# Linear attention: the 64-row remainders of queries and keys, and the block-diagonal feature products, on lower and upper array rows by turns

### Which function is being tuned?

```python
def _performer_relu_attention(q, k, v, projection):       # projection is 64 x 16
    data_normalizer = 1.0 / jnp.sqrt(jnp.sqrt(jnp.asarray(d, q.dtype)))
    qp = jax.nn.relu(jnp.einsum('bhnd,md->bhnm', q * data_normalizer, projection)) + KERNEL_EPS
    kp = jax.nn.relu(jnp.einsum('bhnd,md->bhnm', k * data_normalizer, projection)) + KERNEL_EPS
    k_sum = kp.sum(axis=2)
    d_inv = 1.0 / jnp.einsum('bhnm,bhm->bhn', qp, k_sum)
    context = jnp.einsum('bhnm,bhnd->bhmd', kp, v)
    out = jnp.einsum('bhnm,bhmd->bhnd', qp, context) * d_inv[..., None]
    return out
...
h = h + _L1_attn_ref(_layernorm(h, axis=-1), L1_attn_w_qkv, L1_attn_b_qkv, L1_attn_w_proj, L1_attn_b_proj, L1_attn_projection)
```

### What does the change do?

The second contraction pass of c_qk takes only the 64 rows that hold data: for queries on the lower half of the array, for keys on the upper half, each writing a bank of its own. For that the weights are loaded into the matching half, and GpSimd copies the 64 remainder rows of the input to partitions 64 to 127 for each batch (c_upper). In c_qp and c_kp a product takes the 64 rows that hold its blocks. c_qp issues its first four products as lower and upper by turns into both banks, and its last two, which have only lower rows, after them. c_kp issues for each half of the tokens lower, upper, lower, with 256 columns each; the copy of the two lower ones is one VectorE instruction of 512 columns, that of the upper one has 256. Before each half, TensorE now waits once for both banks.

```diff
@@ -390,8 +390,10 @@
                         sp.dma_start(b_bd[0:E0, :], d[name]).then_inc(loaded[k], 16)
                     elif name == "c_qk":
                         for i in (0, 1):
-                            sp.dma_start(w["c_qk"][:, :, i, 0:C],
-                                         d[name][:, :, i * C:(i + 1) * C]).then_inc(loaded[k], 16)
+                            sp.dma_start(w["c_qk"][:, 0, i, 0:C],
+                                         d[name][:, 0, i * C:(i + 1) * C]).then_inc(loaded[k], 16)
+                            sp.dma_start(w["c_qk"][64 * i:64 * i + 64, 1, i, 0:C],
+                                         d[name][0:64, 1, i * C:(i + 1) * C]).then_inc(loaded[k], 16)
                     elif name in ("b_g", "b_u"):
                         sp.dma_start(w[name][:], d[name][:, 0, :]).then_inc(loaded[k], 16)
                         rest = d[name][0:64, 1, :].rearrange("q (j o c) -> q j o c", o=2, c=128)
@@ -506,7 +508,18 @@
                 pool.tensor_copy(xU[64:128, p, :], xT[0:64, p, 1, :]).then_inc(xu_set[m], 1)
                 pool.wait_ge(xu_set[m], b + 1)
 
+            def c_upper(b, p):
+
+                pool.wait_ge(xt_set[2], b + 1)
+                ge(pool, cq_ps, b - 1)
+                pool.tensor_tensor(carrier[0:1, 3:4], carrier[0:1, 2:3], carrier[0:1, 2:3], ALU.add)
+                pool.tensor_copy(xU[64:128, p, :], xT[0:64, p, 1, :]).then_inc(xu_set[2], 1)
+                pool.wait_ge(xu_set[2], b + 1)
+
             for m in (0, 1):
+                if m == 1:
+                    batches(pool, lambda b, p, first, last: c_upper(b, p))
+
                 def body(b, p, first, last, m=m):
                     if first:
                         upper(m, 0, 0)
@@ -800,9 +813,16 @@
                 ge(pe, cq_set, 4 * b)
                 for i in (0, 1):
                     for tile in (0, 1):
-                        ins = two_k(bank[1 + i][:, tile * N:(tile + 1) * N],
-                                    lambda t: w["c_qk"][:, t, i, 128 * tile:128 * tile + 128],
-                                    lambda t: xT[:, p, t, :])
+                        pe.matmul(bank[1 + i][:, tile * N:(tile + 1) * N], w["c_qk"][:, 0, i, 128 * tile:128 * tile + 128],
+                                  xT[:, p, 0, :], start=tile == 0, stop=False, skip_group_check=True)
+                pe.wait_ge(xu_set[2], b + 1)
+                for tile in (0, 1):
+                    for i in (0, 1):
+                        rows = slice(64 * i, 64 * i + 64)
+                        x = xT[rows, p, 1, :] if i == 0 else xU[rows, p, :]
+                        ins = pe.matmul(bank[1 + i][:, tile * N:(tile + 1) * N],
+                                        w["c_qk"][rows, 1, i, 128 * tile:128 * tile + 128], x,
+                                        start=False, stop=True, skip_group_check=True)
                 ins.then_inc(cq_ps, 1)
 
             def c_v(b, p):
@@ -814,24 +834,32 @@
             def c_qp(b, p):
 
                 pe.wait_ge(cq_set, 4 * b + 4)
-                for u in range(3):
-                    ge(pe, f_set, 7 * b + u - 1)
-                    for i in (0, 1):
-                        pair = 2 * u + i
-                        tile, t = pair // 4, pair % 4
-                        ins = pe.matmul(feat_bank(p, u)[:, i * N:(i + 1) * N], bd[:, t, :],
-                                        qT[:, p, 0, tile, :], start=True, stop=True)
-                    ins.then_inc(f_ps, 1)
+                ge(pe, f_set, 7 * b)
+                for i in (0, 1):
+                    for u in (0, 1):
+                        rows = slice(64 * u, 64 * u + 64)
+                        ins = pe.matmul(feat_bank(p, u)[:, i * N:(i + 1) * N], bd[rows, 2 * u + i, :],
+                                        qT[rows, p, 0, 0, :], start=True, stop=True)
+                        if i == 1:
+                            ins.then_inc(f_ps, 1)
+                ge(pe, f_set, 7 * b + 1)
+                for i in (0, 1):
+                    ins = pe.matmul(feat_bank(p, 2)[:, i * N:(i + 1) * N], bd[0:64, i, :],
+                                    qT[0:64, p, 0, 1, :], start=True, stop=True)
+                ins.then_inc(f_ps, 1)
 
             def c_kp(b, p):
 
                 for half in (0, 1):
-                    for tile, n in ((0, 4), (1, 2)):
-                        u = 3 + 2 * half + tile
-                        ge(pe, f_set, 7 * b + u - 1)
-                        pe.matmul(feat_bank(p, u)[0:P, 0:n * 128],
-                                  qT[:, p, 1, tile, half * P:half * P + P],
-                                  bd[:, 0:n, :], start=True, stop=True).then_inc(f_ps, 1)
+                    low, high = 3 + 2 * half, 4 + 2 * half
+                    ge(pe, f_set, 7 * b + high - 1)
+                    pe.matmul(feat_bank(p, low)[0:P, 0:256], qT[0:64, p, 1, 0, half * P:half * P + P],
+                              bd[0:64, 0:2, :], start=True, stop=True)
+                    high_ins = pe.matmul(feat_bank(p, high)[0:P, 0:256], qT[64:128, p, 1, 0, half * P:half * P + P],
+                                         bd[64:128, 2:4, :], start=True, stop=True)
+                    pe.matmul(feat_bank(p, low)[0:P, 256:512], qT[0:64, p, 1, 1, half * P:half * P + P],
+                              bd[0:64, 0:2, :], start=True, stop=True).then_inc(f_ps, 1)
+                    high_ins.then_inc(fh_ps, 1)
 
             def c_ctx(b, p):
                 pe.wait_ge(f_set, 7 * b + 7)
@@ -1081,7 +1109,8 @@
 
             def c_qk(b, p):
                 sc.wait_ge(cq_ps, b + 1)
-                ge(sc, f_ps, 7 * (b - 1))
+                ge(sc, f_ps, 5 * (b - 1))
+                ge(sc, fh_ps, 2 * (b - 1))
                 for i in (0, 1):
                     for tile in (0, 1):
                         sc.activation(qT[:, p, i, tile, :],
@@ -1568,7 +1597,7 @@
 
             def c_features(b, p):
                 for u in range(3):
-                    dv.wait_ge(f_ps, 7 * b + u + 1)
+                    dv.wait_ge(f_ps, 5 * b + u + 1)
                     if u == 0:
                         ge(dv, co_ps, b)
                     feature(qp[:, 2 * u:2 * u + 2, :].rearrange("q i n -> q (i n)"),
@@ -1576,10 +1605,12 @@
 
             def c_kfeatures(b, p):
                 for half in (0, 1):
-                    for tile, at, n in ((0, 0, 512), (1, 512, 256)):
-                        u = 3 + 2 * half + tile
-                        dv.wait_ge(f_ps, 7 * b + u + 1)
-                        feature(kp[:, half, at:at + n], feat_bank(p, u)[0:P, 0:n]).then_inc(f_set, 1)
+                    u = 3 + 2 * half
+                    dv.wait_ge(f_ps, 5 * b + 4 + half)
+                    feature(kp[:, half, :].rearrange("p (c x) -> p c x", x=256)[:, 0::2, :],
+                            feat_bank(p, u)[0:P, 0:512].rearrange("p (c x) -> p c x", x=256)).then_inc(f_set, 1)
+                    dv.wait_ge(fh_ps, 2 * b + half + 1)
+                    feature(kp[:, half, 256:512], feat_bank(p, u + 1)[0:P, 0:256]).then_inc(f_set, 1)
 
             def c_context(b, p):
```

More of the change, by code:

```diff
@@ L338, in build @@
         up_ps = [sem("up_ps0"), sem("up_ps1")]
-        xu_set = [sem("xu_set0"), sem("xu_set1")]
+        xu_set = [sem("xu_set0"), sem("xu_set1"), sem("xu_set2")]
         glu_set, u_set, gc_set = sem("glu_set"), sem("u_set"), sem("gc_set")
@@ L349, in build @@
         cv_ps, cv_set = sem("cv_ps"), sem("cv_set")
-        f_ps, f_set = sem("f_ps"), sem("f_set")
+        f_ps, fh_ps, f_set = sem("f_ps"), sem("fh_ps"), sem("f_set")
         ctx_ps, ctx_set = sem("ctx_ps"), sem("ctx_set")
@@ L364, in build @@
         n_loads["tok"] += 32
-        n_loads["c"] += 16
+        n_loads["c"] += 48
         n_loads["b"] += 64
```

### What did one profiled run look like?

How to read it: one execution, slowest core, us unless ns; L and a number is a source line. 1 busy time by engine, 2 the same in 40 slices (tenths; PEclk the granted TensorE clock), 3 DMA queues, 4 the chain that set the end, 5 groups by cost and what they waited for, 6 DMA issues and landing times. The chain is left out here.

```text
span 2834.0 us, 41038 instructions
## 1 busy us (share of the span) xinstructions
PE 2251.7 (79%) x11650; PEld 1893.4 (67%) x11650; DVE 1809.2 (64%) x6540; ACT 1347.3 (48%) x3978; POOL 742.2 (26%) x929
## 2 busy tenths in 40 slices
PE   7656676666666666666469999999999899999999
PEld 3446565556556555655457777777888678888888
DVE  3378888888888878898756666664444333433333
ACT  1587687776767767777322232321111122222222
POOL 0144344343444534443402212210000011111110
PEclk9877676776767666776559999999999899999999
DMA  4000000000000000000020000000000000000000
GB/s 107 1 1 1 2 1 1 1 1 1 1 1 1 1 1 1 1 1 1 1 68 1 1 0 0 0 1 1 0 0 0 1 4 7 6 6 6 6 6 9
DMA packets 8941, 17.45 MB, mean 6 GB/s; under 512 B 1910, under 2 KB 7772, under 8 KB 8284
## 3 DMA queue, kind: packets, MB, share of 16 engines
q1 hardware_dynamic: 5920, 12.28, 1.6%
q10 hardware_dynamic: 2848, 3.46, 0.4%
HBM read 12.27 MB, written 3.07 MB: 5 GB/s over the span
## 5 line engine op out<-in xcount | busy, mean ns | idle before, releaser
L967 ACT ACTIVATE late<-arena,late 125x250 bf16<-125x250 f32 x1152 | 562.9, 498 | 133.6 <-DVE late L1282 133.6
L624 PE MATMUL bank<-w_ident,late 125*125 125x125 f32 x768 | 200.6, 406 | 388.2 <-DVE late L1389 387.5
L624 PEld LDWEIGHTS bank<-w_ident,late 125*125 125x125 f32 x768 | 153.9, 281 | 407.4 <-DVE late L1389 404.9
L1511 DVE TENSOR_TENSOR pair<-pair,arena 128x500 f32<-128x500 f32 x192 | 172.7, 905 | 354.8 <-PE bank L758 297.8
L461 POOL TENSOR_SCALAR pair<-arena,late 125x250 bf16<-125x250 f32 x384 | 370.1, 978 | 0.0
L638 PEld LDWEIGHTS bank<-vaug,late 125*125 125x125 f32 x1536 | 265.1, 251 | 99.4 <-ACT late L977 85.1
L604 PE MATMUL bank<-late 128*125 128x251 f32 x768 | 296.5, 529 | 21.5 <-POOL late L441 18.1
L638 PE MATMUL bank<-vaug,late 125*125 125x17 f32 x1536 | 253.6, 302 | 58.1 <-ACT late L977 58.0
L758 PE MATMUL bank<-late,pair 128*125 128x192 f32 x1536 | 274.8, 332 | 0.0
L758 PEld LDWEIGHTS bank<-late,pair 128*125 128x125 f32 x1536 | 246.6, 187 | 30.5 <-issue 21.9
L1062 ACT ACTIVATE pair<-bank 128x500 f32<-128x500 f32 x192 | 104.0, 585 | 293.6 <-PE bank L736 282.4
(11 more groups left out here) (173 smaller groups left out, 4786.1 us busy)
## 6 DMA issues: line engine op xcount, KB each, us to landing
out_h<-osb ACTq DMA_DIRECT2D x16, 187.5 KB
late<-in_d SPq DMA_DIRECT2D x1, 2304.0 KB, 13.6
arena<-in_frames SPq DMA_DIRECT2D x1, 1562.5 KB
late<-in_d SPq DMA_DIRECT2D x1, 1536.0 KB, 6.6
w_b_d<-in_b_d SPq DMA_DIRECT2D x1, 1152.0 KB
w_a_qk<-in_a_qk SPq DMA_DIRECT2D x1, 768.0 KB
w_b_g<-in_b_g SPq DMA_DIRECT2D x1, 768.0 KB
w_b_u<-in_b_u SPq DMA_DIRECT2D x1, 768.0 KB
```

The costliest lines, as they stand in the source:

```text
L624: ins = pe.transpose(bank[4][0:P, kh * N + half * P:kh * N + half * P + P], p_sb[:, s % 2, half, kh * P:kh * P + P], ident[0:P, 0:P])
L967: ins = sc.activation(junk[:, t, :], s_sb[:, ub, t, 0:N], ACT.Sign, bias=thr[:, (n_par(u) + k + 1) % 2, k, t:t + 1], scale=-1.0, accum_out ...
L1511: dv.tensor_tensor(hid[:, s % 2, :, :], gl[:, s % 2, :, :], c, ALU.mult).then_inc(hid_set[1], 1)
```

### How fast was the old version?

| | |
|---|---|
| median of three runs | 2838.53 us |
| the profiled execution | 2835.78 us |
| its span in the trace | 2834.0 us |
| TensorE matmul busy over the span | 2251.7 us (79%) |
| linear attention, 1950 to 2235 us: TensorE busy | 277.89 us of 285.00 |
| the same stretch: VectorE, ScalarE, GpSimd busy | 120.38, 50.62, 0.00 us |
| the same stretch: granted TensorE clock | 0.99 |
| 1400 to 1500 us, top-k attention: TensorE busy, clock | 61.45 us of 100.00, 0.63 |
| 1700 to 1900 us, first mixture: TensorE busy, clock | 188.83 us of 200.00, 1.00 |

### Faster or slower?

Change in run time: +1.9%.

The changed kernel takes 2889.51 us (median of four runs, 2886.81 to 2894.66) against 2838.26 us before (the median of four runs too; a fourth run joined the three of the table above). The ratio is 1.0189 with a 95% interval of 1.0175 to 1.0204: slower by 51 us, and outside the predicted range of 2826 to 2847 us.

What follows compares the result with a forecast made beforehand. TensorE was taken to set the pace in linear attention, busy for 277.89 of 285 us. Per batch, 0.72 us gained, nothing, and 0.5 lost gave net 0.2, some 3 us over 16, hence 2836 us, range 2826 to 2847.

Steps and rivals of the forecast that it cites:

- the 0.99 of the kernel before: Linear attention: TensorE's granted clock, 0.99 while busy for 277.89 of 285 us, taken as the base of the forecast.
- strongest rival: Linear attention: TensorE's busy share falls from 98% to about 86%, clock to 0.95, about 2849 us; slower had chance 0.19.
- Queries and keys: c_qk: four 64-row remainders by turns take 1.05 us instead of 1.77, 0.72 us less for each batch, no wait near.
- Query features: c_qp: four of six products pair up, the last two wait for the first copy; 0.7 us saved become a wait, nothing gained.
- Key features: c_kp: both halves wait for copies, so the part ends at about 2109.1 instead of 2108.62: 0.5 us lost for each batch.
- The sum at full clock: Linear attention: net 0.2 us less for each batch, some 3 us over 16 batches.

### Why was the prediction wrong: the clock fell?

**The main cause: TensorE's clock fell with the 64-row passes.** The kernel went from 2838.26 to 2889.51 us. In linear attention the granted clock went from 0.98 to 0.82, in stretches at 0.50 (1.2 GHz), and the stage went from 304.30 to 356.70 us. A batch that ran at full clock took 18.38 us instead of 18.06, so that only 5 of 51 us are there without the clock. The forecast left the clock at the 0.99 of the kernel before, and that is the step that failed: the fall cost 46 us. The prediction had named a lower clock as its strongest rival, at about 2849 us, and gave slower a chance of 0.19.

**The reason given for the rival was also wrong.** It tied the clock to TensorE's busy share, which was 61% where the clock stood at 0.63, and sized the fall at 0.95. With the new order and waits but products over all 128 rows, TensorE was busy for 90% of the time and the clock stayed at 1.00 over 300 us. With queries and keys alone changed no wait was added, TensorE was busy for 5.00 of 5.00 us in the window in which the clock fell and in the one before it, and the kernel took 2852.19 us. With those remainders as 64-row passes one after another, as long as full ones, it took 2874.97 us. With every feature product over 64 rows, in the order and with the waits of the 128-row ones, it took 2960.91 instead of 2868.11 us, at a clock of 0.74 instead of 1.00 over 300 us of the stage. These last two kernels start their groups at the same times within 0.02 us in a batch at full clock; they differ in the rows of their passes, and in the clock.

Whether the waits had a part beside the 64-row passes is not settled. Filling them with 128-row products that nobody reads took the changed kernel to 2861.8 us: of 46 us of clock 27 were given back, and 19 remained, in falls that began behind the queries and keys. The filling took idle time away and put 128-row work in its place at once, so it does not say which of the two counted. The Trainium skill, "TensorE: Matmul & The Clock Gate", in "A second HAM failure mode: psum-queue depth-cycling", tells of a kernel in which short idle times between groups of products made the clock oscillate. If such short waits were enough here, the run with the changed order and 128-row products would have lost its clock too; it kept 1.00 with waits of up to 1.11 us.

**Queries and keys: right in kind, its size a little off.** Predicted were 0.72 us less for each batch, from the mixture's 1.05 us for four paired products. Measured were 0.57 us: from start to start the group took 2.82 instead of 3.39 us. The changed group was forecast to the hundredth, 3.54 - 0.72 = 2.82, and its paired passes took 1.04 us. What was off is the group before: 3.54 is the duration of its row, which ends 0.15 us after the next row has started. GpSimd's copy ended 1.6 us before it was needed. With this part alone changed the period fell by 0.45, as the context products behind it took 2.71 instead of 2.59 us from start to start.

**Query features: right.** The first four products end early and nothing is gained, since VectorE's division and first copy set the start of the last two: TensorE waits 0.76 us there. The Trainium skill, "TensorEngine Tiling (Array Packing)", in "PSUM Bottleneck", states that tiling speeds up TensorE but not the emptying of PSUM; the trace agrees: with 64-row pairs TensorE waits these 0.76 us for the copy, and with 128-row products in the same order it waited 0.35.

**Key features: right in kind, its size a little off.** Predicted were 0.5 us lost, since one wait for both banks delays each half. From the start of the query features to the transposes of the next input the time went from 6.44 to 7.06 us, 0.62 lost. The forecast put the end of the changed part at 2109.1, 7.08 us after that start, and so met it; its own terms add up to 0.07 less (2105.71 + 1.05 + 0.2 + 1.02 = 2107.98, not 2108.05). The end before was again read from a row's duration, 2107.07 + 1.55 = 2108.62, where the transposes start at 2108.46.

The sum at full clock was forecast at 0.2 us less for each batch and is 0.32 more: 5 us slower instead of 3 faster. The terms that were mis-sized are the gain at the queries and keys (0.57 for 0.72) and the loss at the keys (0.62 for 0.5). A third was left out, 0.27 us: groups of 128-row or 125-row passes that stand next to 64-row ones took longer from start to start, the context products 2.70 instead of 2.59, the output products 2.63 instead of 2.54, the transposes and the projection 1.78 instead of 1.73.

**What stays open.** Whether a pair of 64-row passes counts less than a 128-row pass while both run, or only as its lower and upper parts run out of step, was not separated from the shorter time that the pair takes: pairs (2852.19 us) lost 22 us to the clock and single passes of full length (2874.97 us) 31. For queries and keys the order of the passes changed together with their rows, so there the rows are not isolated as they are for the feature products. Of the feature products on the lower rows a third multiply by zeros; how much of the 93 us comes from that was not tried, but the clock also fell in the two kernels that change only the queries and keys or only the feature products and compute everything. And each group of 64-row passes brings a change from 128-row to 64-row passes and back. No run keeps such changes apart from the rows; the filled kernel has more of them than the changed one and lost less to the clock, 19 us against 46.

In the second mixture of experts of the kernel before, paired 64-row passes ran at a clock of 1.00 from 2300 to 2800 us, between products of 192 and 250 columns:

```profile
2300.00:2800.00 500.00, 498.56 (x2944) 424.50 (x2945) 195.75 (x396) 145.39 (x242) 73.64 (x57) 1.00 0.02 6
```

In linear attention the falls behind c_qk began next to products of 34 columns. That the neighbours matter fits both, but was not tried alone.

### What carries over to other kernels?

A pass over half of the array's rows can cost more than it saves, as in linear attention here, or run at full clock, as in the second mixture: look at the granted clock in short windows, not at TensorE's busy time, which rose by 26 us here while work was taken away. Before packing products, ask who empties the banks: the time saved between two copies of VectorE came back as waits. Take what a group costs before the change from the start of one row to the start of the next, and not from a row's duration: that alone mis-sized two terms by 0.15 us each. And judge the period at full clock and the clock apart; here they were 5 us and 46.

### What did the hardware show that was not expected?

- 64-row passes in place of 128-row ones of the same length, order and waits (a third of the products then had zero weights) came with a granted clock of 0.74 instead of 1.00 over 300 us, and the kernel took 93 us longer.
- Idle time of 28.5 in 300 us, in waits of 0.34 to 1.11 us, left the clock at 1.00 when all products had 125 to 128 rows.
- With the remainders of queries and keys on 64 rows the clock fell to 0.57 and 0.50 in windows in which TensorE was busy for 5.00 of 5.00 us, with the window before it as busy.
- 128-row products that nobody reads, put into its waits, made the changed kernel 28 us faster.
